# An LSTM of 256 steps: the o gates summed and read in two halves, from one PSUM bank for each half that two blocks of steps share

**Profiler page.** One profiled execution on the slowest core, in us unless ns is written; L12 is line 12 of the kernel. 1 busy time (PEld: TensorE's weight loads), 2 busy tenths in 40 slices (PEclk: granted clock), 3 DMA queues, 4 the chain that ended last, 5 costly groups with the idle time before them and its releaser, 6 DMA issues.

```text
span 530.0 us, 30567 instructions
## 1 busy us (share of the span) xinstructions
PE 472.6 (89%) x13131; PEld 416.3 (79%) x13142; DVE 367.9 (69%) x2734; ACT 234.9 (44%) x1350; POOL 8.3 (2%) x21
## 2 busy tenths in 40 slices
PE   7488999999989999898999989899998989999885
PEld 4477887888878788887878878788887878888774
DVE  3467767777777777777677777767777676777765
ACT  1234444444444444444444444444444444444442
POOL 4100000000000000000000000000000000000000
PEclk9599999999999999999999999999999999999999
DMA  6000000000000000000000000000000000000000
GB/s 219 0 5 3 4 4 23 4 23 5 3 24 4 24 3 20 8 4 23 4 24 4 20 6 4 23 4 24 4 14 13 4 24 3 14 4 13 4 4 23
DMA packets 5656, 8.53 MB, mean 16 GB/s; under 512 B 624, under 2 KB 5008, under 8 KB 5520
## 3 DMA queue, kind: packets, MB, share of 16 engines
q1 hardware_dynamic: 5088, 6.18, 3.9%
q10 hardware_dynamic: 432, 0.40, 0.3%
HBM read 4.48 MB, written 2.10 MB: 12 GB/s over the span
## 4 chain that ended last, share of the span: by engine, by line
PE 58%; DVE 26%; issue 7%; ACT 7%; POOL 0%; POOLq 0%; DVEq 0%
PE ifg_ps L698 43%; DVE tg L388 11%; DVE uv L384 9%; ACT tg L278 6%; DVE H_hi L396 6%; PE o_ps L698 5%; PE ifg_ps L622 4%; PE y_ps L637 2%; PE o_ps L622 2%; PE o_ps L746 1%; PE turn_ps L603 1%; PE turn_ps L641 1%; DVE row_max L342 0%; PE ifg_ps L631 0%; PE y_ps L647 0%
## 5 line engine op out<-in xcount | busy, mean ns | idle before, releaser
L698 PE MATMUL ifg_ps<-H_hi,wh_hi 128*128 128x32 f16 x3060 | 195.4, 177 | 42.2 <-DVE H_hi L396 39.6
L698 PEld LDWEIGHTS ifg_ps<-H_hi,wh_hi 128*128 128x128 f16 x3060 | 147.3, 96 | 94.2 <-DVE H_hi L396 93.4
L278 ACT ACTIVATE tg<-ifg_ps 128x24 f32<-128x24 f32 x510 | 97.4, 191 | 222.4 <-PE ifg_ps L698 200.9
L698 PE MATMUL ifg_ps<-H_hi,wh_lo 128*128 128x32 f16 x3060 | 191.9, 176 | 0.0
L384 DVE SCALAR_TENSOR_TENSOR uv<-tg 128x16 f32<-128x16 f32 x512 | 87.8, 172 | 114.5 <-ACT tg L278 114.0
L698 PE MATMUL ifg_ps<-H_lo,wh_hi 128*128 128x32 f16 x3060 | 153.6, 176 | 0.0
L698 PEld LDWEIGHTS ifg_ps<-H_hi,wh_lo 128*128 128x128 f16 x3060 | 148.4, 96 | 0.0
L698 PEld LDWEIGHTS ifg_ps<-H_lo,wh_hi 128*128 128x128 f16 x3060 | 112.7, 96 | 0.0
L285 ACT ACTIVATE tc<-tg 128x8 f32<-128x8 f32 x512 | 104.6, 204 | 16.3
L622 PE MATMUL ifg_ps<-XT,wx_sb 128*128 128x128 f32 x384 | 90.2, 323 | 8.9 <-POOL bias_parts L594 4.5
L388 DVE SCALAR_TENSOR_TENSOR tg<-uv 128x8 f32<-128x8 f32 x512 | 85.4, 167 | 17.5
(11 more groups left out here) (96 smaller groups left out, 250.3 us busy)
## 6 DMA issues: line engine op xcount, KB each, us to landing
out_dram<-o_sb SPq DMA_DIRECT2D x16, 128.0 KB, 2.3
x_in<-in_x_dram SPq DMA_DIRECT2D x15, 128.0 KB, 2.7
wh_sb<-in_L_cond_Wh_dram SPq DMA_DIRECT2D x2, 512.0 KB, 4.3
wx_sb<-in_L_cond_Wx_dram SPq DMA_DIRECT2D x2, 512.0 KB, 6.0
w_sb<-in_L_cond_weight_dram ACTq DMA_DIRECT2D x1, 256.0 KB, 6.6
x_in<-in_x_dram ACTq DMA_DIRECT2D x1, 128.0 KB, 5.3
bias_rows<-in_L_cond_b_dram SPq DMA_DIRECT2D x3, 4.0 KB
cond_sb<-in_cond_dram ACTq DMA_DIRECT2D x1, 8.0 KB
```

The lines of the kernel that those rows point to most:

```text
L278: nc.scalar.activation(tg[r][h][:, 0:3, :], gates, ACT.Tanh, scale=unscale_reg).then_inc(tg_ready[h], 1)
L698: ins = nc.tensor.matmul(to[:, window, :], w[:, k, cols], part[k][:, s % WIN], start=False, stop=True, skip_group_check=True)
```

**Starting point.**

- median of 3 runs: 533.04 us (532.89 to 533.62)
- the profiled execution's own time: 531.76 us
- its span: 530.0 us
- TensorE clock granted, mean of the span: 0.986
- PE matmul busy: 472.6 us (89%), 13131 instructions
- PE weight load busy: 416.3 us (79%)
- VectorE (DVE) busy: 367.9 us (69%), 2734 instructions
- ScalarE (ACT) busy: 234.9 us (44%), 1350 instructions
- share of the chain that ended last: PE 58%, DVE 26%, issue 7%, ACT 7%

**Task.**

```python
# x [8, 256, 256] (sequences, steps, features), cond [8, 256], hidden size 256
def _lstm(x, h0, Wx, Wh, b):
    H = h0.shape[1]
    xW = jnp.einsum('ntd,dk->ntk', x, Wx) + b
    def step(carry, xw_t):
        prev_h, prev_c = carry
        a = xw_t + prev_h @ Wh
        i = jax.nn.sigmoid(a[:, :H])
        f = jax.nn.sigmoid(a[:, H:2 * H])
        o = jax.nn.sigmoid(a[:, 2 * H:3 * H])
        g = jnp.tanh(a[:, 3 * H:])
        next_c = f * prev_c + i * g
        next_h = o * jnp.tanh(next_c)
        return ((next_h, next_c), next_h)
    ...
x = x + _lstm(x, cond, Wx, Wh, b)
# second layer: y = cond
ys = y * scale
d = jax.lax.rsqrt(jnp.einsum('bi,io->bo', ys * ys, weight * weight) + EPS)
x = x + jnp.einsum('bsi,io->bso', x * ys[:, None, :], weight) * d[:, None, :]
```

**Patch.** The o sums of each half get a bank of their own, in which both blocks have their places (q), instead of a bank for each block with both halves. The o products run half by half, with a semaphore for each half, and ScalarE takes tanh of each half's o sums in an instruction of its own, just ahead of that half's cell-state tanh. Since no product may open a bank any more in which the other block's sums are in use, VectorE sets the next block's place to zero (`zero_o`, after steps 4 and 5), and TensorE waits for that. Ahead of the next block's o products (after steps 6, 7, 14 and 15) and o bias products (after steps 11 and 15), TensorE waits until ScalarE has finished the cell-state tanh of the same half and of the same step (`tc_ready`). Warm-up products go to other banks.

```diff
--- before.py
+++ after.py
@@ -126,7 +126,7 @@
 
 
         ifg_ps = [[pb(f"ifg_ps{q}{h}", [P, 4, BT, N]) for h in HALVES] for q in range(2)]
-        o_ps = [pb(f"o_ps{q}", [P, 2 * KC, BT, N]) for q in range(2)]
+        o_ps = [pb(f"o_ps{h}", [P, 4, BT, N]) for h in HALVES]
         turn_ps = pb("turn_ps", [P, 512])
         xT_ps = turn_ps[:, 0:KC * P]
         r_ps = turn_ps[:, KC * P:2 * KC * P]
@@ -177,7 +177,8 @@
 
         gates_ready = [sem(f"gates_ready{h}") for h in HALVES]
         tg_ready = [sem(f"tg_ready{h}") for h in HALVES]
-        o_summed = sem("o_summed")
+        o_summed = [sem(f"o_summed{h}") for h in HALVES]
+        o_zeroed = [sem(f"o_zeroed{h}") for h in HALVES]
         uv_ready = [sem(f"uv_ready{h}") for h in HALVES]
         c_ready = [sem(f"c_ready{h}") for h in HALVES]
         tc_ready = [sem(f"tc_ready{h}") for h in HALVES]
@@ -277,10 +278,10 @@
                     gates = first_gates[:, h, 0:3] if t == 0 else ifg_ps[q][h][:, 0:3, s, :]
                     nc.scalar.activation(tg[r][h][:, 0:3, :], gates, ACT.Tanh,
                                          scale=unscale_reg).then_inc(tg_ready[h], 1)
-                act.wait_ge(o_summed, t + 1)
-                gates = first_gates[:, :, 3] if t == 0 else o_ps[q][:, 0:KC, s, :]
-                nc.scalar.activation(to[r][:], gates, ACT.Tanh, scale=unscale_reg)
                 for h in HALVES:
+                    act.wait_ge(o_summed[h], t + 1)
+                    gates = first_gates[:, h, 3] if t == 0 else o_ps[h][:, q, s, :]
+                    nc.scalar.activation(to[r][:, h], gates, ACT.Tanh, scale=unscale_reg)
                     act.wait_ge(c_ready[h], t + 1)
                     nc.scalar.activation(tc[r][h][:], tg[1 - r][h][:, 3, :], ACT.Tanh,
                                          scale=0.5).then_inc(tc_ready[h], 1)
@@ -440,6 +441,11 @@
                 nc.vector.scalar_tensor_tensor(out=o_sb[:, m % 2, cols], in0=r_ps[:, cols], scalar=0.5, in1=yd_sb[:, cols],
                                                op0=ALU.mult, op1=ALU.add).then_inc(o_ready, 1)
 
+            def zero_o(n, h):
+                dve.wait_ge(tc_ready[h], (n - 1) * BT + s_of_zero[h] + 1)
+                nc.vector.memset(o_ps[h][:, n % 2], 0.0).then_inc(o_zeroed[h], 1)
+
+            s_of_zero = (4, 5)
             steps_of_root = [0]
 
             def root_op(ins):
@@ -482,6 +488,8 @@
                         spread(s - 12)
                 else:
                     m = n - 1
+                    if n + 1 < NB and 4 <= s < 4 + KC:
+                        zero_o(n + 1, s - 4)
                     if s < KC:
                         residual(m, s)
                     elif s < 2 * KC:
@@ -511,8 +519,9 @@
                     if t == 0 and h == 0:
 
                         dve.wait_ge(first_summed, 3)
-                        nc.vector.tensor_tensor(first_gates[:, :, 3], h0_gates[:, :, 3], o_ps[0][:, 0:KC, 0, :],
-                                                ALU.add).then_inc(o_summed, 1)
+                        for g in HALVES:
+                            nc.vector.tensor_tensor(first_gates[:, g, 3], h0_gates[:, g, 3], o_ps[g][:, 0, 0, :],
+                                                    ALU.add).then_inc(o_summed[g], 1)
                 if t == NB * BT - 1:
                     for h in HALVES:
                         dve.wait_ge(tc_ready[h], NB * BT)
@@ -606,12 +615,12 @@
             def gate_at(q, h, gate):
 
                 col = (0, 1, 3, 2)[gate] * HID + h * P
-                to = ifg_ps[q][h][:, gate] if gate < 3 else o_ps[q][:, h]
+                to = ifg_ps[q][h][:, gate] if gate < 3 else o_ps[h][:, q]
                 return to, slice(col, col + P)
 
             def opens_bank(h, gate):
 
-                return gate == 0 or (gate == 3 and h == 0)
+                return gate == 0
 
             def gates_from_x(n, piece):
 
@@ -664,11 +673,15 @@
                     ins.then_inc(demod_turned, 1)
                 if n == NB - 1:
 
-                    warm_up(1, o_ps[0])
+                    warm_up(1, ifg_ps[0][1])
                 if n + 1 < NB:
                     if s == 0:
                         pe.wait_ge(XT_ready, n + 2)
+                    if s // KC % GATES == 3:
+                        pe.wait_ge(tc_ready[s // (KC * GATES)], n * BT + s + 1)
                     gates_from_x(n + 1, s)
+                    if s >= BT // 2 and (s - BT // 2) % GATES == 3:
+                        pe.wait_ge(tc_ready[(s - BT // 2) // GATES], n * BT + s + 1)
                     if s >= BT // 2:
                         gates_from_bias((n + 1) % 2, s - BT // 2)
                 if n > 0:
@@ -719,11 +732,13 @@
                 hi_products(1, 1)
                 products(1, 1, H_lo, wh_hi).then_inc(gates_ready[1], 1)
 
-                for k in range(KC):
-                    for part, w in ((H_hi, wh_hi), (H_hi, wh_lo), (H_lo, wh_hi)):
-                        for h in HALVES:
+                for h in HALVES:
+                    if n > 0 and n + 1 < NB and s == 5 + h:
+                        pe.wait_ge(o_zeroed[h], n)
+                    for k in range(KC):
+                        for part, w in ((H_hi, wh_hi), (H_hi, wh_lo), (H_lo, wh_hi)):
                             ins = products(k, h, part, w, [3])
-                ins.then_inc(o_summed, 1)
+                    ins.then_inc(o_summed[h], 1)
 
             def step(n, s):
                 if n == 0 and s == 1:
@@ -746,13 +761,15 @@
                     nc.tensor.matmul(bank[:].rearrange("p a t s -> p (a t s)"), warm[:, 0:P], warm[:], start=True, stop=True)
 
             pe.wait_ge(warm_set, 1)
-            warm_up(WARM_UPS[0], o_ps[1])
+            for h in HALVES:
+                warm_up(1, o_ps[h])
+            warm_up(WARM_UPS[0] - 2, ifg_ps[0][1])
             pe.wait_ge(ident_ready, 1)
             pe.wait_ge(cond_loaded, 16)
             for k in range(KC):
                 ins = nc.tensor.transpose(y_ps[:, k * N:(k + 1) * N], cond_sb[:, k * P:(k + 1) * P], ident[0:N, 0:N])
             ins.then_inc(condT_ready, 1)
-            warm_up(WARM_UPS[1], o_ps[1])
+            warm_up(WARM_UPS[1], ifg_ps[0][1])
 
             pe.wait_ge(h0_ready, 2)
             for k in range(KC):
@@ -787,7 +804,7 @@
                 for s in range(BT):
                     step(n, s)
 
-            warm_up(2, o_ps[0])
+            warm_up(2, ifg_ps[0][1])
             pe.wait_ge(R_early, 1)
             pe.wait_ge(Z_early, 1)
             pe.wait_ge(o_ready, 2 * (NB - 1))
```

**Outcome.** Slower: a run takes 4.5% more time than it did.

The changed kernel takes 557.07 us (median of 4 runs, 556.63 to 557.69) against 533.0 us (532.89 to 533.62): ratio 1.045, 95% interval 1.0432 to 1.0468, slower by 24.1 us. The time lies inside the predicted range of 543 to 558 us and 5.6 us over the predicted 551.5 us.

The account below looks back on a forecast made before the run. The prediction took the recurrence to bound the kernel, 255 later steps of about 1.94 us each. It summed 533.0 - 5 (early o tanh) + 24 (waits) to about 552 us and predicted 551.5 us, range 543 to 558.

Parts of the forecast that it names:

- The price of the waits: TensorE's o input products after steps 6, 7, 14, 15: held for the cell tanh, about 1.6 us per block, 24 us.
- The wait after step 11 alone: TensorE's wait ahead of the o bias product after step 11: fits into idle time, no cost.
- setting the next block's place to zero: Two zeroings per block on VectorE: fall into its idle time, no cost.
- The saving of 5 us by the early o tanh: First half's cell tanh on ScalarE: no longer follows the o tanh, about 0.02 us on 255 steps, 5 us.
- the second half keeps its pace: Second half's path in each step: unchanged by the split, while the first half's saving was counted.
- The predicted 18.5 us: Whole kernel: 533.0 us less 5 saved plus 24 added, about 552 us, predicted as 551.5 us.
- The possible gain of 25 us: Each step: both halves move up by 0.1 us, time about 531 us; chance of faster 0.07.

**Why the prediction's direction and size were right, and where a step of it was wrong.**

**The main cause.** The changed kernel is slower because TensorE, which works in program order, is held at four places in each block of 16 steps until the cell tanh of the running step has ended, before it may write the next block's input products into the o bank that the two blocks now share. The kernel before with these waits alone, its banks and its tanh untouched, took 558.6 us, against 557.1 us of the changed kernel and 533.0 us of the kernel before. With the waits kept but ended by the tanh that reads the o sums, 0.24 and 0.22 us earlier, the changed kernel took 543.0 us.

**The price of the waits: the reasoning right, the size 1.3 us too large.** The prediction had the next step 0.35 us late after steps 6 and 7 and 0.42 and 0.48 late after 14 and 15, 1.6 us a block and 24 us in all. (By its own times the plain delay after 14 is 0.40 us, and a bias product follows there as well as after 15.) The traces have 0.32, 0.32, 0.44 and 0.44 us, 1.52 us in each of blocks 1 to 14 and 1.25 in block 0, 22.7 us in all. The dense row of products did start 0.35 and 0.47 us later behind the hidden state (0.57 and 0.69 us instead of 0.22). But that hidden state itself came 13 ns sooner, and a row started right behind other work was 11 ns shorter than one started from idle, which the prediction did not count. The reasoning held: the work that filled TensorE's idle time is pushed to the end of that idle time, and what sticks out delays a dense row of products. The wait after step 11 alone cost nothing, as forecast, and neither did setting the next block's place to zero: with the waits alone, and no zeroing, the kernel was no faster.

**The saving of 5 us by the early o tanh, wrong.** The prediction took 0.02 us off each of 255 steps because the cell tanh of the first half no longer follows the o tanh. Two things were wrong.

- Its size: the cell tanh does start 21 ns sooner behind the cell state (201 ns instead of 222), but the hidden state starts only 13 ns sooner (442 instead of 455). From the tanh's start to the hidden state's it took 232 ns right behind the o tanh and 241 ns alone. So the later recorded start of the tanh behind another overstated its delay by 9 ns.
- Its reach: the step that failed is the path. The prediction said that the second half keeps its pace, and took the first half's saving in full all the same. The second half did keep its pace, and in the kernel before its low part was made just in time for TensorE's row. With the row 13 ns earlier, TensorE waits 14 ns for it in the middle, and the step stays at 1.940 us (1.939 before). With two more products of 25 ns each ahead of that point, which cover the wait, the steps with no wait for a tanh took 1.975 us with the split and 1.989 without: the saving is real, 14 ns, but only once the other half has slack.

**The lower clock, not foreseen.** In the recurrence before, the granted clock shows no stretch at the lower level. In the changed kernel it falls to 0.5, the 1.2 GHz level, at six of the pairs of long waits at the end of a block; ahead of one TensorE had been busy for 2.2 of 3.5 us, where it had been for 3.2 before. This makes blocks 1 to 14 about 1.15 us longer and the last block 0.1. No run held the clock apart from the waits: this term is read from the trace. The Trainium skill, page "TensorE: Matmul & The Clock Gate", section "What's actually happening", describes a clock that depends on how busy TensorE has recently been. The traces agree in this: 2.2 of 3.5 us busy ahead of the lower level, 3.2 of 3.5 us at the same place in the kernel before, which stayed at the higher one.

**The sum.** 22.7 us for the waits and 1.2 for the clock, with nothing saved, make 23.9; measured were 24.1. The predicted 18.5 us were 5.6 short, of which the missing saving is 5. That the two other misses, waits priced 1.3 us too high and 1.2 us of clock not foreseen, nearly cancel is luck.

**The possible gain of 25 us** that the prediction gave a small chance did not come about: it needed both halves to move up by 0.1 us a step, and the first moved up by 0.013 us and the second not at all.

**Why the waits can't just be left out.** The Trainium skill, page "PSUM — Partial Sum Buffer", section "PSUM bank collisions raise a hardware error", states that two different engines that access the same bank and quadrant (32 partitions) at the same time raise an error, whether they touch the same bytes or not. No run here shows what would happen without them. All eight banks are in use in this kernel, so the split without sharing a bank across blocks was not tried; the steps of the changed kernel with no wait, 1.940 us, are the nearest measurement of it.

**What to carry to other kernels.**

When two phases are made to share a bank or buffer, look at what the filler work of an in-order engine now has to wait for: if the hold ends by some time later than the filler used to start, it costs that time less the idle time that stood behind the filler, and all of that reaches the end when a dense row follows. Release on the instruction that really reads the buffer, not on a later one: here that took 14 of the 24 us back. Before a saving on one of two interleaved paths is counted, follow the other to the point where they meet; if it arrives just in time, the saving is zero (here 1.940 us a step against 1.939), and a few short dummy instructions ahead of that point show whether it is there.

**What the runs showed that was not expected.**

- Products of 32 columns start 25 ns apart in a dense row, 39 ns once at the start of a row after idle time and 28 ns there right behind other work; two dummy products lengthened the step of the kernel before by their 50 ns (1.939 to 1.989 us). The Trainium skill, page "TensorE: Matmul & The Clock Gate", section "Wait — 56ns, not 53.3ns?", gives a start-to-start time of about 25 ns as a floor for small products; the traces agree.
- The o tanh on half as many elements costs nearly the same: 168 ns (mean of both halves) for 8 elements per partition, 184 ns for 16. ScalarE was busy 32 us longer in the changed kernel, and the steps with no wait took as long as before.
- The lower clock came at only some of the pairs of long waits: six of fifteen in the changed kernel, nine with the waits alone, eight in the changed kernel with two more products a step, and two with the shorter waits. Yet the waits are the same in every block, with idle times of TensorE of at most 0.64 us. What picks the blocks was not settled.
